# Moving the softmax reciprocal and normalisation of an attention unit one pipeline slot later

## The chip, the cores and the metric

The kernel runs on one core of a Trainium2 chip. The metric is the device time of one execution in microseconds. Before the change it is 779.41 us, the median of 3 runs (779.39 to 780.11).

## What is computed

The reference is one transformer layer with adaptive layer norm on 2 x 1024 tokens of width 256: a modulated layer norm, attention with 16 query heads and 4 key/value heads of width 128, rotary embedding and a causal window of 64 keys, a gated residual, a second modulated norm, and a feed-forward part with 8 experts of which each token takes its best 2. What matters here is the attention:

```python
scores = jnp.einsum('bhqd,bhkd->bhqk', q, k) / np.sqrt(HD)
scores = jnp.where(allowed[None, None], scores, -jnp.inf)   # j <= i and i - j <= 64
weights = jax.nn.softmax(scores, axis=-1)
out = jnp.einsum('bhqk,bhkd->bhqd', weights, v)
```

## The kernel before

The attention is cut into 64 units. A unit is 128 tokens by the 4 query heads that share one key/value head; its windowed scores fill one PSUM bank of 128 x 512. One unit goes through the engines as follows. TensorE adds a mask and the score products (`scores`, L600 to L631). VectorE takes the negated row maximum of the four 128-column groups (`row_max`, L1170 to L1175). ScalarE forms four exponentials and their row sums (L840). VectorE takes the reciprocal of the 128 x 4 row sums (L1207). GpSimd multiplies the 128 x 512 exponentials by it (L1366, `probs`). TensorE transposes the four blocks into the bank `t_ps` (`transposed`, L633 to L641); ScalarE and VectorE split the transposed block into two f16 parts (L826, L1190, tile `pT`). TensorE multiplies by the values (`attend`, L643), the two engines split that result too (L833, L1198, tile `att`), and TensorE projects it (`project`, L659).

The order of the work is written out by hand, with no planner: every engine walks the same list of slots (`slot_list`, k from -10 to 81), and in slot k each takes a fixed sequence of pieces that belong to units k, k-1, k-2 and k-3. Engines meet through semaphores alone. TensorE's program for slot k (L677 to L689) is this:

```python
scores(k)
for e in RING.get(k, ()): entry(e)
transposed(k - 1)      # waits for s_normalized of unit k - 1 (L634)
attend(k - 2)
project(k - 3)
```

Beside the units, a "ring" of projections runs through two PSUM banks: in each slot one query projection for a later unit, and in many slots a second entry (keys, values, transposed norms, router). An entry that is a query or key is rotated. ScalarE writes the swapped halves into `zrot` (L817, L818), VectorE takes the bank times the cosine into `arot` (`take`, L1079), GpSimd multiplies `zrot` by the sine (L1375), and GpSimd (L1361), or in some slots VectorE (L1107), adds the two. ScalarE and VectorE then split the sum into two f16 parts (L873 and `low`, L1112). GpSimd adds in slot k the entry of slot k-1, which VectorE has taken from its bank in slot k.

VectorE has two orders in a slot (L1182 to L1213). A slot is "crowded" when its own ring list or that of the slot before has two entries. In a crowded slot VectorE first takes the entries of slot k-1, then the row maximum of unit k, then the split of `pT` for unit k-2 and that of `att` for unit k-3. In a slot that is not crowded it does `pT`, row maximum, `att`, and only then takes the entry. In both, the reciprocal of unit k follows and waits for ScalarE's exponentials of the same unit, and behind it stand the rotation, the `low` splits and what else the slot holds (norm statistics and applications, residuals, router steps). GpSimd's slot is: add of the entry of slot k-1, `probs` of unit k, sine product of the entry of slot k, then norm powers, residual pieces, and the writes of rows by indirect DMA (L1351). Of the 64 unit slots, 15 are not crowded: 18, 34, 48 to 54 and 58 to 63; in ten of them (18, 34, 48 to 54, 58) there is one query to take and to add.

After the last unit come the loading and splitting of the experts' weights, the router's last steps, and a loop of 39 expert tiles.

Of the kernel before, what the change touches and what calls it, by code (L numbers as in the profile page):

```python
# [20 lines left out]
P = 128  # L21
# [24 lines left out]
UNITS = HALVES * PER_HALF  # L46
# [69 lines left out]
def layer_kernel(nc, x, wq, bq, wk, bk, wv, bv, wo, bo, w_gate, w1, w3, w2, c_t, wmod,  # L116
# [8 lines left out]
    with ExitStack() as ctx:  # L125
# [40 lines left out]
        exps = sb("exps", [P, 2, 4, P], f32)  # L166
        probs = sb("probs", [P, 2, 4, P], f32)
# [26 lines left out]
        row_sum = sb("row_sum", [P, 2, 4], f32)  # L194
        inv_sum = sb("inv_sum", [P, 2, 4], f32)
# [114 lines left out]
        s_exped = sem("exped")  # L310
# [640 lines left out]
        def _(dve):  # L951
# [225 lines left out]
            for k in slot_list():  # L1177
                if k == FIRST_SLOT + 1:
                    modulation_and_biases()
                    split_wk()  # L1180

                crowded = max(len(RING.get(k, ())), len(RING.get(k - 1, ()))) > 1  # L1182
                if crowded:
                    for e in RING.get(k - 1, ()):
                        take(e)
                    row_max(k)
                if 0 <= k - 2 < UNITS:
                    u = k - 2
                    dve.wait_ge(s_pT_hi, u + 1)
                    S_(pT[:, u % 2, 1, :], t_ps[:, :], P_SCALE, pT[:, u % 2, 0, :], ALU.mult, ALU.subtract  # L1190
                       ).then_inc(s_pT_lo, 1)
                if not crowded:
                    row_max(k)
                if 0 <= k - 3 < UNITS:
                    u = k - 3
                    g = u // HALF % NKV
                    dve.wait_ge(s_att_hi, u + 1)
                    S_(att[:, u % 2, 1].rearrange("p h n -> p (h n)"), o_ps[:, :],  # L1198
                       bias_c[:, NQ + NKV + g:NQ + NKV + g + 1],
                       att[:, u % 2, 0].rearrange("p h n -> p (h n)"), ALU.add, ALU.subtract  # L1200
                       ).then_inc(s_att_lo, 1)
                if not crowded:
                    for e in RING.get(k - 1, ()):
                        take(e)
                if 0 <= k < UNITS:
                    dve.wait_ge(s_exped, k + 1)
                    V.reciprocal(inv_sum[:, k % 2, :], row_sum[:, k % 2, :]).then_inc(s_summed, 1)  # L1207
                for e in RING.get(k - 1, ()):
                    if e in ON_VECTOR:
                        rotate(e)  # L1210
                for e in RING.get(k - 2, ()):
                    if e in SPLIT_AT:
                        low(e)  # L1213
                if k == -8:
                    split_wv()
                if k in (-7, -6):
                    split_wq(k + 7)
                if -5 <= k < -1:
                    split_wo(k + 5)
                if k == FIRST_SLOT:  # L1220
                    statistics(0)
                    normalize(0)
                elif k in NORM_AT:
                    statistics(NORM_AT[k])
                elif k - 1 in NORM_AT and k - 1 != FIRST_SLOT:
                    normalize(NORM_AT[k - 1])
                if -1 <= k < 9:
                    if k == -1:
                        dve.wait_ge(s_wide_taken, 4)
                        dve.wait_ge(s_small_in, SMALL_IN)  # L1230
                    form_gates(k + 1)
                if (h := tail_at(k, 17)) is not None:
                    residual(h, 0)
                if (h := tail_at(k, 19)) is not None:
                    residual(h, 1)
                if (h := tail_at(k, 22)) is not None:
                    modulate(h)
                if (h := tail_at(k, 25)) is not None and h < HALVES - 1:
                    dve.wait_ge(s_pay_hi, h + 1)
                    V.tensor_tensor(pay[:, :, E:2 * E], xn[:, :, :], pay[:, :, 0:E], ALU.subtract  # L1240
                                    ).then_inc(s_pay_lo, 1)
                if (h := tail_at(k, 28)) is not None:
                    gate_choice(h)
                if (h := tail_at(k, 29)) is not None:
                    second_choice(h)
                if (h := tail_at(k, 31)) is not None:
                    placing(h)
                if (h := tail_at(k, 32)) is not None:
                    gate_weights(h)
                for n in SPLIT_X.get(k, ()):  # L1250
                    if n in VECTOR_X:
                        split_expert(n)
# [73 lines left out]
        def _(pool):  # L1326
# [28 lines left out]
            for k in slot_list():  # L1355
                for e in RING.get(k - 1, ()):
                    if e in ON_POOL:
                        a, r = arot[:, SPLIT_AT[e] % NA, :], ROPED_AT[e]
                        pool.wait_ge(s_turned, r + 1)
                        pool.wait_ge(s_ring_freed, NTH[e] + 1)  # L1360
                        Q.tensor_tensor(a, a, zrot[:, r % NZ, :], ALU.add).then_inc(s_rotated_pool, 1)  # L1361
                if 0 <= k < UNITS:
                    pool.wait_ge(s_summed, k + 1)
                    if k >= 2:
                        pool.wait_ge(s_probs_t, k - 1)
                    Q.tensor_tensor(probs[:, k % 2], exps[:, k % 2],  # L1366
                                    inv_sum[:, k % 2, :].unsqueeze(2).to_broadcast([P, 4, P]), ALU.mult
                                    ).then_inc(s_normalized, 1)
                for e in RING.get(k, ()):
                    if e in ROPED_AT:  # L1370
                        r = ROPED_AT[e]
                        half = (e[1] if e[0] == "k" else e[1] // PER_HALF) % 2
                        z = zrot[:, r % NZ, :]
                        pool.wait_ge(s_swapped, r + 1)
                        Q.tensor_tensor(z, z, sin_s[:, half * 512:(half + 1) * 512], ALU.mult  # L1375
                                        ).then_inc(s_turned, 1)
                if k == -5:
                    pool.wait_ge(s_wq_lo, 2 * EC)
                    Q.memset(valx[:, :, 0, :], 0.0).then_inc(s_pool_ready, 1)
                if k in NORM_AT:  # L1380
                    rsqrt(NORM_AT[k])
                if 9 <= k % (2 * PER_HALF) < 9 + TILES and 0 <= k < UNITS:
                    b = k // (2 * PER_HALF)
                    t = b * TILES + k % (2 * PER_HALF) - 9
                    if t == b * TILES:
                        pool.wait_ge(s_gates_ready, 1)
                        pool.wait_ge(s_normed, 2 * b + 2)
                    Q.tensor_tensor(x_s[:, t, :], x_s[:, t, :], ga_bo[:, b, :], ALU.add).then_inc(s_residual, 1)
                if k == PER_HALF * (HALVES - 1) + 24:
                    for i, rows in enumerate((pay, pay_again)):  # L1390
                        pool.wait_ge(s_pay_hi, HALVES + i)
                        Q.tensor_tensor(rows[:, :, E:2 * E], xn[:, :, :], rows[:, :, 0:E], ALU.subtract
                                        ).then_inc(s_pay_lo, 1)
                for n in SPLIT_X.get(k, ()):
                    if n in POOL_X:
                        at = X_ORDER[n] // 3 * PER_X + X_ORDER[n] % 3 * 2048
                        pool.wait_ge(s_expert_scaled, POOL_X.index(n) + 1)
                        Q.tensor_tensor(region[:, at + 1024:at + 2048], xst(n), region[:, at:at + 1024],
                                        ALU.subtract).then_inc(s_expert_lo_pool, 1)

                for d, c, tiles in ((32, 0, (0, 1)), (33, 0, (2, 3)), (34, 1, (0, 1)), (35, 1, (2, 3))):
                    if (h := tail_at(k, d)) is not None and h < HALVES - 1:
                        if tiles[0] == 0:
                            set_places(h, c, pay)
                        route(h, c, pay, tiles)
                if k == PER_HALF * (HALVES - 1) + 32:
                    set_places(HALVES - 1, 0, pay)
                    set_places(HALVES - 1, 1, pay_again)
                    route(HALVES - 1, 0, pay, range(HALF))
                    route(HALVES - 1, 1, pay_again, range(HALF))  # L1410
# [72 lines left out]
```

## Time and profile before

| quantity | value |
|---|---|
| time, median of 3 runs | 779.41 us (779.39 to 780.11) |
| span of the profiled execution | 779.1 us |
| VectorE (DVE) busy | 573.1 us, 74% |
| TensorE (PE) busy | 593.0 us, 76% |
| ScalarE (ACT) busy | 447.6 us, 57% |
| GpSimd (POOL) busy | 416.4 us, 53% |
| row maxima of units 0 and 63 start at | 55.70 us and 488.67 us |

The profiled execution has no time of its own beside its span; the span is 0.3 us below the median, so what lies around it is small. Times in rows are microseconds from the start of the span, and an engine's busy time counts an instruction that is blocked by another engine's access as busy. The end of a VectorE instruction lies some 0.08 us behind the start of the next when both run back to back, so the step from start to start is what an instruction costs there.

### The profile page before, as it was taken

Reading aid. Unit: us, or ns where it says so; the run is one execution under the profiler, and the core shown is the slowest. Engines: PE = TensorE matmul, PEld = TensorE weight load, DVE = VectorE, ACT = ScalarE, POOL = GpSimd, SP = SyncE. Lnnn points to the kernel's source line nnn. Section 1 sums busy time; section 2 is a strip of 40 time slices with the busy share of each in tenths; the row PEclk is TensorE's granted clock in tenths of the full one; section 3 lists DMA queues with packets and bytes.
Section 4 is the critical chain, followed back from the end, with each engine's and each line's share of the span. In section 5 each row is a group of like instructions: output and inputs, shape, how many; then the busy total and the mean of one; then the engine's idle time right before and its main releaser. Section 6 shows DMA issues by size and latency. Waiting matters only on the chain.

```text
span 779.1 us, 13645 instructions
## 1 busy us (share of the span) xinstructions
PE 593.0 (76%) x4211; PEld 398.1 (51%) x4245; DVE 573.1 (74%) x945; ACT 447.6 (57%) x1095; POOL 416.4 (53%) x336
## 2 busy tenths in 40 slices
PE   3946998799896777898876897620599999999900
PEld 3423665466574555575554575420366666666600
DVE  5788999889989999989999977998333333333336
ACT  3757788788696667697665676663133333333331
POOL 1477678787586678588777662475022222222224
PEclk9978899999999999999998799855799999999975
DMA  8710020000010001110000035563111111111163
GB/s 327 229 42 1 1 55 1 1 1 1 13 36 1 1 15 41 24 33 1 1 28 29 1 109 190 167 222 104 55 49 51 53 52 48 53 52 52 45 189 134
DMA packets 35061, 48.93 MB, mean 63 GB/s; under 512 B 5309, under 2 KB 26175, under 8 KB 34752
## 3 DMA queue, kind: packets, MB, share of 16 engines
q1 hardware_dynamic: 31600, 39.85, 16.3%
q0 software_dynamic: 3408, 8.41, 3.0%
q8 instruction: 28, 0.46, 0.2%
q14 instruction: 25, 0.20, 0.1%
HBM read 32.63 MB, written 12.60 MB: 58 GB/s over the span
## 4 chain that ended last, share of the span: by engine, by line
DVE 35%; PE 33%; ACT 12%; issue 9%; POOL 3%; DMA 3%; SPq 3%; POOLq 0%; ACTq 0%; DVEq 0%
ACT exps L840 8%; DVE q_s L1112 6%; DVE neg_max L1174 4%; DVE arot L1079 3%; PE score L511 3%; PE o_ps L511 3%; PE o_ps L512 3%; PE o_ps L513 3%; PE t_ps L725 2%; PE score L512 2%; PE score L513 2%; PE y L511 2%; PE y L512 2%; PE y L513 2%; POOL routed L1351 2%
## 5 line engine op out<-in xcount | busy, mean ns | idle before, releaser
L840 ACT ACTIVATE exps<-score,neg_max 128x128 f32<-128x128 f32 x256 | 90.6, 367 | 102.6 <-DVE neg_max L1174 102.6
L1375 POOL TENSOR_TENSOR zrot<-zrot,sin_s 128x512 f32<-128x512 f32 x80 | 122.1, 1535 | 23.1 <-ACT zrot L818 23.1
L1366 POOL TENSOR_TENSOR probs<-exps,inv_sum 128x512 f32<-128x512 f32 x64 | 88.1, 1377 | 72.9 <-DVE inv_sum L1207 72.8
L1414 POOL DMA_INDIRECT results<-q_s,hT x39 | 38.4, 985 | 160.1 <-ACT q_s L917 160.1
L1361 POOL TENSOR_TENSOR arot<-arot,zrot 128x512 f32<-128x512 f32 x65 | 86.2, 1328 | 50.2 <-DVE arot L1079 48.9
L511 PE MATMUL ring<-hT,region 128*128 128x512 f16 x160 | 65.8, 411 | 55.8 <-DVE arot L1079 49.2
L672 PE MATMUL y<-region,att 128*128 128x256 f16 x768 | 100.6, 284 | 2.0 <-DVE att L1198 2.0
L672 PEld LDWEIGHTS y<-region,att 128*128 128x128 f16 x768 | 78.4, 102 | 14.5 <-DVE att L1198 2.3
L911 ACT ACTIVATE q_s<-t_ps 128x512 f16<-128x512 f32 x39 | 23.3, 597 | 103.0 <-PE t_ps L725 102.9
L1302 DVE SCALAR_TENSOR_TENSOR q_s<-y,q_s 128x512 f32<-128x512 f32 x39 | 27.0, 691 | 60.9 <-PE y L513 60.9
L1287 DVE TENSOR_TENSOR q_s<-t_ps,q_s 128x512 f16<-128x512 f32 x39 | 27.0, 692 | 60.6 <-ACT q_s L911 60.6
L1112 DVE TENSOR_TENSOR q_s<-arot,q_s 128x512 f16<-128x512 f32 x64 | 71.2, 1114 | 0.0
L512 PE MATMUL ring<-hT,region 128*128 128x512 f16 x160 | 65.8, 411 | 0.0
L513 PE MATMUL ring<-hT,region 128*128 128x512 f16 x160 | 65.5, 410 | 0.0
L1079 DVE SCALAR_TENSOR_TENSOR arot<-ring,bias_c,region 128x512 f32<-128x512 f32 x80 | 58.5, 743 | 7.6 <-ACT zrot L818 7.1
L817 ACT ACTIVATE zrot<-ring,bias_c 64x512 f32<-64x512 f32 x80 | 54.8, 685 | 6.2 <-PE ring L513 4.3
L640 PE MATMUL t_ps<-ident_f,probs 128*128 128x128 f32 x256 | 40.9, 284 | 21.9 <-DVE pT L1190 21.6
L511 PEld LDWEIGHTS ring<-hT,region 128*128 128x128 f16 x160 | 16.4, 103 | 78.1 <-DVE arot L1079 57.4
L818 ACT ACTIVATE zrot<-ring,bias_c 64x512 f32<-64x512 f32 x80 | 54.5, 681 | 1.0
L840 ACT ACTIVATION_READ_ACCUMULATOR exps<-score,neg_max 128x1 f32 x256 | 52.2, 204 | 0.0
L640 PEld LDWEIGHTS t_ps<-ident_f,probs 128*128 128x128 f32 x256 | 30.5, 146 | 37.0 <-issue 31.5
L628 PE MATMUL score<-region,q_s 128*128 128x128 f16 x256 | 47.1, 222 | 2.2 <-DVE q_s L1112 0.6
(205 smaller groups left out, 1705.1 us busy)
## 6 DMA issues: line engine op xcount, KB each, us to landing
hT<-routed SPq DMA_DIRECT2D x39, 128.5 KB, 2.0
region<-results SPq DMA_DIRECT2D x16, 256.0 KB, 5.7
region<-region SPq DMA_DIRECT2D x12, 256.0 KB, 4.3
stage<-in_w SPq DMA_DIRECT2D x6, 512.0 KB, 5.0
hT<-in_w SPq DMA_DIRECT2D x6, 512.0 KB, 5.3
arot<-in_w SPq DMA_DIRECT2D x6, 512.0 KB, 3.7
q_s<-in_w SPq DMA_DIRECT2D x6, 512.0 KB, 4.3
x_s<-in_x SPq DMA_DIRECT2D x4, 512.0 KB, 7.1
```

What stands on the lines that cost most here:

```text
L511: mm(out_ap, lhs(0), rhs(0), start=first, stop=False)
L512: mm(out_ap, lhs(0), rhs(1), start=False, stop=False)
L513: return mm(out_ap, lhs(1), rhs(0), start=False, stop=last)
L640: last = nc.tensor.transpose(t_ps[:, j * P:(j + 1) * P], probs[:, k % 2, j, :], ident_f[:, :])
L672: last = mm(cols, att[:, k % 2, sa, n, :], wo_s[:, sw, g * HG + n, :], start=(g == 0 and n == 0 and i == 0 and u % 2 == 0), stop=(g == 3 a ...
L817: A(z[0:64], bank[64:P, :], ACT.Identity, bias=bias_c[64:P, col:col + 1])
L840: last = A(exps[:, k % 2, j, :], score[k % 2][:, j * P:(j + 1) * P], ACT.Exp, bias=neg_max[:, k % 2, j:j + 1], accum_out=row_sum[:, k % 2, ...
L1079: last = S_(arot[:, SPLIT_AT[e] % NA, :], bank[:, :], bias_c[:, col:col + 1], cos_s[:, half * 512:(half + 1) * 512], ALU.add, ALU.mult)
L1112: V.tensor_tensor(lo, src, hi, ALU.subtract).then_inc(s_split_lo, 1)
L1361: Q.tensor_tensor(a, a, zrot[:, r % NZ, :], ALU.add).then_inc(s_rotated_pool, 1)
L1366: Q.tensor_tensor(probs[:, k % 2], exps[:, k % 2], inv_sum[:, k % 2, :].unsqueeze(2).to_broadcast([P, 4, P]), ALU.mult).then_inc(s_normali ...
L1375: Q.tensor_tensor(z, z, sin_s[:, half * 512:(half + 1) * 512], ALU.mult).then_inc(s_turned, 1)
```

## The change

In slot k VectorE now takes the reciprocal of unit k-1 in place of unit k, and earlier in the slot: directly behind the row maximum of unit k (in a crowded slot behind row maximum and `pT`), ahead of the `att` split. It still waits for the exponentials of its own unit, k-1. GpSimd in slot k forms `probs` of unit k-1 in place of unit k, at the same place in its slot. TensorE's and ScalarE's programs are the same.

```diff
                 if not crowded:
                     row_max(k)
+                if 0 <= k - 1 < UNITS:
+                    u = k - 1
+                    dve.wait_ge(s_exped, u + 1)
+                    V.reciprocal(inv_sum[:, u % 2, :], row_sum[:, u % 2, :]).then_inc(s_summed, 1)
                 if 0 <= k - 3 < UNITS:
...
                 if not crowded:
                     for e in RING.get(k - 1, ()):
                         take(e)
-                if 0 <= k < UNITS:
-                    dve.wait_ge(s_exped, k + 1)
-                    V.reciprocal(inv_sum[:, k % 2, :], row_sum[:, k % 2, :]).then_inc(s_summed, 1)
...
-                if 0 <= k < UNITS:
-                    pool.wait_ge(s_summed, k + 1)
-                    if k >= 2:
-                        pool.wait_ge(s_probs_t, k - 1)
-                    Q.tensor_tensor(probs[:, k % 2], exps[:, k % 2],
-                                    inv_sum[:, k % 2, :].unsqueeze(2).to_broadcast([P, 4, P]), ALU.mult
+                if 0 <= k - 1 < UNITS:
+                    u = k - 1
+                    pool.wait_ge(s_summed, u + 1)
+                    if u >= 2:
+                        pool.wait_ge(s_probs_t, u - 1)
+                    Q.tensor_tensor(probs[:, u % 2], exps[:, u % 2],
+                                    inv_sum[:, u % 2, :].unsqueeze(2).to_broadcast([P, 4, P]), ALU.mult
                                     ).then_inc(s_normalized, 1)
```

## Rows read from the trace of the kernel before

**Rows 1.** The waits: engine, line waited for, us in total, times, longest.
```profile
DVE inv_sum L1207 <- ACT exps L840: 27.4, 64, 2.8
```

**Rows 2.** The windows: us, then busy us (count) of PE, PEld, DVE, ACT, POOL, clock, DMA.
```profile
95.00:110.00 15.00, 14.89 (x124) 11.16 (x125) 13.94 (x22) 13.49 (x35) 11.55 (x8) 1.00 0.28 70
...
390.00:443.00 53.00, 39.66 (x283) 27.72 (x287) 50.43 (x73) 31.97 (x91) 38.34 (x33) 0.87 0.06 21
```

**Rows 3.** The timeline of VectorE: slot 6 (crowded) and the next row maximum.
```profile
98.86 0.68 DVE L1174 TENSOR_REDUCE neg_max<-score 128x4 f32<-128x512 f32 x1
99.45 0.68 DVE L1190 SCALAR_TENSOR_TENSOR pT<-t_ps,pT 128x512 f16<-128x512 f32 x1
100.05 0.74 DVE L1198 SCALAR_TENSOR_TENSOR att<-o_ps,bias_c,att 128x512 f16<-128x512 f32 x1
101.11 0.18 DVE L1207 RECIPROCAL inv_sum<-row_sum 128x4 f32<-128x4 f32 x1 [0.32 <-ACT exps L840]
101.20 0.66 DVE L1112 TENSOR_TENSOR q_s<-arot,q_s 128x512 f16<-128x512 f32 x1
101.78 1.53 DVE L1019 SCALAR_TENSOR_TENSOR gates<-xn 128x512 f32<-128x512 f32 x1
...
104.61 0.68 DVE L1174 TENSOR_REDUCE neg_max<-score 128x4 f32<-128x512 f32 x1
```

**Rows 4.** The timeline of GpSimd in slot 6.
```profile
98.77 1.27 POOL L1361 TENSOR_TENSOR arot<-arot,zrot 128x512 f32<-128x512 f32 x1
101.37 1.40 POOL L1366 TENSOR_TENSOR probs<-exps,inv_sum 128x512 f32<-128x512 f32 x1 [1.33 <-DVE inv_sum L1207]
102.73 1.72 POOL L1375 TENSOR_TENSOR zrot<-zrot,sin_s 128x512 f32<-128x512 f32 x1
```

**Rows 5.** The timeline of TensorE: the transposes of slots 6 and 23.
```profile
101.12 0.60 PE L640 MATMUL t_ps<-ident_f,probs 128*128 128x128 f32 x4
...
213.38 0.63 PE L640 MATMUL t_ps<-ident_f,probs 128*128 128x128 f32 x4
```

**Rows 6.** The timeline, row maxima: of units 0, 5, 23, 24 and 63.
```profile
55.70 0.69 DVE L1174 TENSOR_REDUCE neg_max<-score 128x4 f32<-128x512 f32 x1 [0.26 <-PE score L630]
...
93.10 0.68 DVE L1174 TENSOR_REDUCE neg_max<-score 128x4 f32<-128x512 f32 x1
...
211.96 0.67 DVE L1174 TENSOR_REDUCE neg_max<-score 128x4 f32<-128x512 f32 x1
...
217.08 0.69 DVE L1174 TENSOR_REDUCE neg_max<-score 128x4 f32<-128x512 f32 x1
...
488.67 0.67 DVE L1174 TENSOR_REDUCE neg_max<-score 128x4 f32<-128x512 f32 x1
```

**Rows 7.** The timeline of slots that are not crowded: row maxima of units 48 and 55, and slots 49 and 50.
```profile
390.57 0.68 DVE L1174 TENSOR_REDUCE neg_max<-score 128x4 f32<-128x512 f32 x1
...
399.69 0.74 DVE L1079 SCALAR_TENSOR_TENSOR arot<-ring,bias_c,region 128x512 f32<-128x512 f32 x1
...
400.58 1.26 POOL L1361 TENSOR_TENSOR arot<-arot,zrot 128x512 f32<-128x512 f32 x1 [0.49 <-DVE arot L1079]
...
406.95 4.50 DVE L1112 TENSOR_TENSOR q_s<-arot,q_s 128x512 f16<-128x512 f32 x1
...
408.64 1.04 POOL L1366 TENSOR_TENSOR probs<-exps,inv_sum 128x512 f32<-128x512 f32 x1
...
443.22 0.68 DVE L1174 TENSOR_REDUCE neg_max<-score 128x4 f32<-128x512 f32 x1
```

**Rows 8.** The transposes of slot 53 in the timeline, and the window behind them.
```profile
427.68 1.08 PE L640 MATMUL t_ps<-ident_f,probs 128*128 128x128 f32 x4 [3.67 <-DVE pT L1190]
...
430.00:433.00 3.00, 3.00 (x15) 2.02 (x14) 3.00 (x3) 2.76 (x5) 3.00 (x3) 0.50 0.00 0
```

**Rows 9.** The timeline of GpSimd behind the last unit.
```profile
491.17 1.04 POOL L1366 TENSOR_TENSOR probs<-exps,inv_sum 128x512 f32<-128x512 f32 x1 [4.11 <-DVE inv_sum L1207]
493.01 1.05 POOL L1345 COPY pay<-tok_s 128x4 int32<-128x4 int32 x1 [0.80 <-issue]
```

## The prediction

> **What bounds the kernel now.** I read the page's busy shares, then the waits, then the windows, then the timeline of single slots. The 64 unit slots run from 55.70 to 488.67 [rows 6], 433 of the 779 us, and only they hold what is moved. The waits show the cost that the change goes for: VectorE idles 27.4 us ahead of the 64 reciprocals, for the exponentials [rows 1]. In the windows the reader is to see that VectorE is nearly always busy (13.94 of 15 us), and that where two projections share the slot TensorE is so too (14.89 of 15); later, in the slots with one projection, TensorE has room, and there its clock averages 0.87 [rows 2].
>
> In slot 6, counted from its row maximum, VectorE does row maximum and pT in 0.60 each, then att; it waits 0.32, takes the reciprocal at 2.25, then a `low` that ends at 3.00; the next operation with both inputs in SBUF lasts 1.53 instead of 0.66, because GpSimd's `probs` is running: it holds until 102.77, and the operation ends 0.54 behind that [rows 3, 4]. So VectorE pays twice, for the wait and for `probs` lying beside its SBUF work. TensorE's transposes run at 2.26, of the unit before, whose `probs` was ready long ago, and the next row maximum comes 3.49 behind them [rows 3, 5].
>
> **What the change takes away and adds, step by step.** The wait for the exponentials is satisfied a slot early, so the 0.32 goes; the reciprocal itself (0.18, some 0.10 in step) stays. It now stands ahead of att, so att, `low` and the rest are 0.10 later and 0.32 earlier.
>
> *The new loop.* TensorE in slot k transposes unit k-1 ahead of the scores of unit k+1. Until now nothing of slot k was needed for it. Now it needs the reciprocal behind row maximum k, which needs the scores of unit k. That closes a ring: row maximum and pT 0.60 + 0.60, reciprocal 0.18, hand-over 0.08 (101.29 to 101.37), `probs` 1.04 when nothing holds it up (the 1.40 in slot 6 is 1.04 behind the `low` that it met) [rows 3, 4, 7], so the transposes come at 2.50; then 3.49 to the next row maximum in slot 6 and 3.70 in slot 23 [rows 3, 5, 6]. A crowded slot can't be shorter than 6.0 to 6.2 us; I take 6.2. Before, 15 crowded slots are shorter, from 5.12 (slot 23) to 6.01: nos. 5, 6, 7, 9, 15, 16, 19, 23, 24, 39, 40, 42, 43, 56, 57; slot 5 (93.10 to 98.86) and slot 23 stand in the rows [rows 3, 6]. They add up to 83.2; 15 x 6.2 is 93.0. **+9.8 us**, firm, since the ring is made of dependences.
>
> *Slots that are not crowded, with a query.* Here GpSimd adds the rotated query before `probs`, and VectorE takes it only behind row maximum 0.60, reciprocal 0.10 and att 0.66. The take starts at 1.36, the add 0.89 behind its start (399.69 to 400.58) at 2.25; `low`, no longer behind a reciprocal that waits, starts first and keeps the add off to 2.66; add 1.26, `probs` 1.04: transposes at 5.0 [rows 3, 7]. With 3.5 to the next row maximum the slot is 8.5. There are ten (18, 34, 48 to 54, 58), 69.8 us in all before, of which seven lie between 390.57 and 443.22, 7.52 each [rows 7]; ten at 8.5 are 85. **+15.2 us.**
>
> *The clock in these ten.* In slot 6 two projections lie between scores and transposes and are done at 2.26; one is done at some 1.2, and TensorE then waits 3.8 for `probs`. Where it now waits 3.67 us the transposes behind take 1.08 instead of 0.60, and the next window has the lower level, 1.2 GHz [rows 5, 8]. A half-speed stretch costs half its length once transposes to scores are on the path. The mean of 0.87 in the seven slots means 26% of the time at the low level, 2 us in a slot of 7.52, so 1.0 us a slot; bounds 0 and 3 us (6 us at the low level; slot 53 has it at 427.68 and still in the window to 433.0). **+10 us.** The Trainium skill ("TensorE: Matmul & The Clock Gate", the part on the clock gate) says that the slow clock is what an idle array falls back to and that activity releases it; the row agrees, and by that rule longer waits in each of the ten slots speak against the change.
>
> *The other 38 slots* last 433.0 - 83.2 - 69.8 = 280.0 us, 7.4 each, paced by VectorE. `probs` now runs from 1.46 to 2.50, beside pT's end and att, which don't meet it (0.68 and 0.74 always). The first SBUF operation waits to 2.50 and ends at 3.08 (3.00 before, -0.08), but the second is free: it ends at 3.66 where it ended at 4.46. That is 0.8 less when the second is such an operation, nothing or 0.1 more when it is norm statistics or a take. A third operation can still meet the sine product, which starts behind ScalarE's swap at 3.7 as before. Some of the gain stops at the floor of 6.2. I take 0.65 a slot: **-24.7 us**. Bounds: +3 (only the 0.08) and -44 (all at 6.2). The Trainium skill ("SBUF — State Buffer", Who interferes with whom) has it that such a VectorE instruction and a GpSimd one exclude each other for a whole instruction, whoever starts first. By that rule VectorE waits for one instruction at most, and the term is as above; the 4.50 us of slot 50 [rows 7] spans an add, a `probs` and a sine product, so it can be three. By the row, every further slot of that kind would add 3.8 us; two more would take back a third of the gain. I go by single waits and keep this for the high end.
>
> *Other queues.* ScalarE: the exponentials of unit k+1 need the `probs` of unit k-1, at 2.50 of slot k, more than 4 us early: nothing. GpSimd's sine product, residual piece and row writes stood behind `probs` and still do, with their inputs later than it: nothing in crowded slots; if GpSimd had no room it would show in the add. SP waits for none of the moved steps. Behind the last unit, `probs` of 63 moves into slot 64 ahead of the row places and row writes that started at 493.01 [rows 9]; with pT of slot 64 and the reciprocal ahead of it, it ends near 495.1, and the copy behind it is 1 to 2 us later: **+1.3**. Bounds 0 and 3.
>
> **Sum:** +9.8 +15.2 +10 -24.7 +1.3 = +11.6. On the profiled span, 779.1, that is 790.7; the median stands 0.3 higher: **791.0 us**.
>
> **Rivals.**
> *Faster: VectorE stays the pace-setter.* If the gain in the 38 slots comes near its bound (third operations escape the sine product as well) and the clock costs nothing: +9.8 +15.2 +1.3 -44 = -18, 762 us. For it: VectorE is the busiest engine of the stage and every slot of over 6.9 us has two or three SBUF operations. Against: the ring's floor. Also here, if `low` does not get ahead of the add, ten slots are 0.4 shorter. Chance 0.19.
> *No change:* the clock term is nothing and the rest cancels, +1.6, or with 1.5 us more gain, 779.4. The wait does go, so "does nothing" is only this cancelling. Chance 0.06.
> *Slower, as forecast:* 784 to 803. Chance 0.60. The point from which it turns slower is the arrival of `probs` on TensorE: it decides in each slot that VectorE alone would finish in under 6.2 (8.5 where not crowded).
> *Much slower: clock and starving.* The ten slots each pay 3 us for the clock, +30 in place of +10, or five more VectorE operations sit behind three of GpSimd's (+19): about +31, 811 us. For it: slots 50 and 53 [rows 7, 8]. Against: once TensorE is on the path it also works more steadily. Chance 0.15.
>
> **Numbers.** Predicted 791.0. The range of 8 in 10 goes from 771, half way into the faster case, to 810, the edge of the worst. About 0.2% (1.6 us) is what a measurement of this kernel can tell from no change; faster 0.19, same 0.06, slower 0.75.
>
> **What would show it.** In the waits, 27.4 us of VectorE for the exponentials should be gone, and TensorE's transposes should wait for GpSimd's `probs` in most slots, tens of us in all, with VectorE's row maximum waiting for the scores. Slot 6 should last 6.0 to 6.2, with its transposes at 2.5; the seven slots from unit 48 to 55 together 60 to 75 us instead of 52.65, with a clock below 0.87. VectorE's second SBUF operation should be near 0.66 us. I am wrong if slots 5, 6, 23 keep their 5.1 to 5.8 us (then the ring isn't there), if the seven slots stay under 55 us, or if the 38 others lose more than 1 us each.

## The result and the profile after

The changed kernel takes 810.55 us (median of 4 runs, 809.61 to 811.77) against 779.53 for the kernel before on the same chip (779.39 to 780.11): 1.0383 times as long, 95% interval 1.0354 to 1.0411. The profiled run is the one of 811.77 us. Its span is 809.9 us, 30.8 more than that of before. In this run 1.9 us lie outside the span, not the 0.3 that the section on the kernel before takes; the difference of the two spans holds without it.

The waits of the changed kernel (same columns as [rows 1]). The wait of VectorE for the exponentials is gone from the list; the two new ones are TensorE's for `probs` and VectorE's for the scores behind it.
```profile
PE t_ps L640 <- POOL probs L1368: 82.6, 48, 4.1
...
DVE neg_max L1174 <- PE score L630: 60.4, 40, 6.5
```

The row maxima of units 0, 6, 7, 48, 55, 60 and 63, against [rows 3, 6, 7]:
```profile
55.36 0.69 DVE L1174 TENSOR_REDUCE neg_max<-score 128x4 f32<-128x512 f32 x1 [0.27 <-PE score L630]
...
95.79 0.69 DVE L1174 TENSOR_REDUCE neg_max<-score 128x4 f32<-128x512 f32 x1 [0.97 <-PE score L630]
...
101.88 0.69 DVE L1174 TENSOR_REDUCE neg_max<-score 128x4 f32<-128x512 f32 x1 [0.97 <-PE score L630]
...
390.27 0.68 DVE L1174 TENSOR_REDUCE neg_max<-score 128x4 f32<-128x512 f32 x1
...
462.64 0.69 DVE L1174 TENSOR_REDUCE neg_max<-score 128x4 f32<-128x512 f32 x1 [2.52 <-PE score L630]
...
496.25 0.69 DVE L1174 TENSOR_REDUCE neg_max<-score 128x4 f32<-128x512 f32 x1 [0.35 <-PE score L630]
...
517.73 0.69 DVE L1174 TENSOR_REDUCE neg_max<-score 128x4 f32<-128x512 f32 x1 [2.01 <-PE score L630]
```
From unit 0 to unit 63 the slots take 462.37 us, where they took 432.97: 29.4 of the 30.8 us. The stretch behind row maximum 63 is 1.74 longer and the one ahead of row maximum 0 is 0.34 shorter. Row maxima are a good ruler for such a kernel, so every run below is told in the same four sums of slot lengths, in us:

| kernel | median | 15 short crowded slots | ten uncrowded with a query | slots 59 to 62 | 34 other crowded | of the ten: slots 48 to 54 |
|---|---|---|---|---|---|---|
| before | 779.53 | 83.15 | 69.80 | 23.19 | 256.83 | 52.65 |
| after | 810.55 | 92.63 | 104.18 | 26.97 | 238.59 | 72.37 |

In slot 6 the reader is to see the ring. TensorE is through with its two projections at 98.35, and `probs` comes at the same moment; the transposes stand 2.55 behind the row maximum, and the next row maximum 3.54 behind them. VectorE, which set the pace before, now idles 0.97 ahead of the row maxima of units 6 and 7. The operations behind att, 1.11 and 0.68, are the two that took 0.66 and 1.53 in [rows 3]. VectorE, GpSimd and TensorE in slot 6 of the timeline:
```profile
96.40 0.68 DVE L1190 SCALAR_TENSOR_TENSOR pT<-t_ps,pT 128x512 f16<-128x512 f32 x1
97.00 0.17 DVE L1197 RECIPROCAL inv_sum<-row_sum 128x4 f32<-128x4 f32 x1
97.08 0.72 DVE L1202 SCALAR_TENSOR_TENSOR att<-o_ps,bias_c,att 128x512 f16<-128x512 f32 x1
97.72 1.11 DVE L1112 TENSOR_TENSOR q_s<-arot,q_s 128x512 f16<-128x512 f32 x1
98.76 0.68 DVE L1019 SCALAR_TENSOR_TENSOR gates<-xn 128x512 f32<-128x512 f32 x1
...
97.24 1.04 POOL L1368 TENSOR_TENSOR probs<-exps,inv_sum 128x512 f32<-128x512 f32 x1 [1.22 <-DVE inv_sum L1197]
...
98.34 0.66 PE L640 MATMUL t_ps<-ident_f,probs 128*128 128x128 f32 x4
```

Slot 49 is one of the ten that are not crowded, from its row maximum at 401.03 to the next at 411.55 (6.16 before). TensorE has nothing to do for 4.04 us, until the take, the add and `probs` are through; and then its projection of the attention result, 12 products that take 1.47 in a full-speed slot, needs 2.34 for ten of them. VectorE, GpSimd and TensorE in slot 49:
```profile
402.37 0.74 DVE L1079 SCALAR_TENSOR_TENSOR arot<-ring,bias_c,region 128x512 f32<-128x512 f32 x1
...
411.55 0.69 DVE L1174 TENSOR_REDUCE neg_max<-score 128x4 f32<-128x512 f32 x1 [3.20 <-PE score L630]
...
403.25 1.57 POOL L1362 TENSOR_TENSOR arot<-arot,zrot 128x512 f32<-128x512 f32 x1 [3.53 <-DVE arot L1079]
404.79 1.49 POOL L1368 TENSOR_TENSOR probs<-exps,inv_sum 128x512 f32<-128x512 f32 x1
...
406.33 0.66 PE L640 MATMUL t_ps<-ident_f,probs 128*128 128x128 f32 x4 [4.04 <-POOL probs L1368]
...
408.06 2.34 PE L672 MATMUL y<-region,att 128*128 128x256 f16 x10
```
The windows of that slot (columns of [rows 2]; the number behind GpSimd's busy time and count is the granted clock), and the one of slots 48 to 54:
```profile
404.00:406.00 2.00, 0.00 (x0) 0.00 (x0) 1.34 (x2) 1.29 (x2) 2.00 (x2) 1.00 0.00 0
406.00:406.50 0.50, 0.17 (x1) 0.17 (x2) 0.00 (x0) 0.00 (x0) 0.50 (x2) 1.00 0.00 0
406.50:407.00 0.50, 0.50 (x6) 0.43 (x6) 0.00 (x0) 0.00 (x0) 0.50 (x1) 0.87 0.00 0
407.00:408.00 1.00, 1.00 (x6) 0.76 (x5) 0.34 (x1) 0.60 (x1) 0.84 (x2) 0.50 0.00 0
408.00:410.00 2.00, 2.00 (x12) 1.39 (x11) 0.35 (x1) 0.69 (x1) 1.63 (x2) 0.50 0.18 66
410.00:411.00 1.00, 1.00 (x11) 0.80 (x10) 0.00 (x0) 0.00 (x0) 0.00 (x0) 0.86 0.37 132
...
390.27:462.64 72.37, 45.19 (x282) 30.64 (x284) 41.33 (x72) 33.46 (x91) 39.43 (x34) 0.81 0.04 16
```
TensorE resumes at 406.33 at 2.4 GHz, falls to 1.2 GHz within the next microsecond, and has 2.4 GHz again within the one from 410. With 0.13 us at the low level in the second half-microsecond, 3.0 to 410.0 and 0.28 behind it, some 3.4 us of this slot are at half speed, and half of that, 1.7 us, is what it costs when all of it lies between the transposes and the next row maximum.

### The profile page after: what moved, and what is told of

Read it like the earlier page. It is cut to its first block, busy times and chain, and to the rows that moved or that the text cites. A ratio compares the mean times of both kernels' runs of the same rounds, so it can differ in the third digit from the quotient of the medians.

```text
span 809.9 us, 13645 instructions
## 1 busy us (share of the span) xinstructions
PE 598.6 (74%) x4211; PEld 402.9 (50%) x4245; DVE 547.9 (68%) x945; ACT 450.2 (56%) x1095; POOL 386.8 (48%) x336
## 4 chain that ended last, share of the span: by engine, by line
PE 43%; DVE 24%; issue 11%; POOL 11%; DMA 3%; ACT 3%; SPq 3%; POOLq 0%; DVEq 0%; ACTq 0%
PE y L672 7%; POOL probs L1368 4%; PE o_ps L511 3%; PE o_ps L512 3%; PE o_ps L513 3%; DVE q_s L1112 3%; POOL arot L1362 3%; PE t_ps L640 3%; PE score L511 3%; DVE arot L1079 2%; DVE neg_max L1174 2%; PE t_ps L725 2%; PE score L513 2%; PE score L512 2%; DVE att L1202 2%
## 5 line engine op out<-in xcount | busy, mean ns | idle before, releaser
L1377 POOL TENSOR_TENSOR zrot<-zrot,sin_s 128x512 f32<-128x512 f32 x80 | 108.7, 1363 | 78.6 <-ACT zrot L818 77.6
L1362 POOL TENSOR_TENSOR arot<-arot,zrot 128x512 f32<-128x512 f32 x65 | 89.2, 1373 | 65.8 <-DVE arot L1079 64.4
L672 PE MATMUL y<-region,att 128*128 128x256 f16 x768 | 110.4, 301 | 1.0 <-DVE att L1202 1.0
L640 PE MATMUL t_ps<-ident_f,probs 128*128 128x128 f32 x256 | 44.1, 297 | 82.6 <-POOL probs L1368 82.6
L1368 POOL TENSOR_TENSOR probs<-exps,inv_sum 128x512 f32<-128x512 f32 x64 | 71.3, 1114 | 60.8 <-DVE inv_sum L1197 60.7
L672 PEld LDWEIGHTS y<-region,att 128*128 128x128 f16 x768 | 83.2, 108 | 18.6 <-DVE att L1202 1.5
L511 PE MATMUL ring<-hT,region 128*128 128x512 f16 x160 | 62.7, 392 | 30.3 <-DVE arot L1079 24.7
L1174 DVE TENSOR_REDUCE neg_max<-score 128x4 f32<-128x512 f32 x64 | 44.0, 687 | 60.6 <-PE score L630 60.4
L1112 DVE TENSOR_TENSOR q_s<-arot,q_s 128x512 f16<-128x512 f32 x64 | 66.5, 1041 | 0.0
L513 PE MATMUL ring<-hT,region 128*128 128x512 f16 x160 | 62.9, 393 | 0.0
L512 PE MATMUL ring<-hT,region 128*128 128x512 f16 x160 | 62.9, 393 | 0.0
L1190 DVE SCALAR_TENSOR_TENSOR pT<-t_ps,pT 128x512 f16<-128x512 f32 x64 | 43.6, 681 | 14.3 <-ACT pT L826 14.3
```

The source lines that it names most:

```text
L511: mm(out_ap, lhs(0), rhs(0), start=first, stop=False)
L512: mm(out_ap, lhs(0), rhs(1), start=False, stop=False)
L513: return mm(out_ap, lhs(1), rhs(0), start=False, stop=last)
L640: last = nc.tensor.transpose(t_ps[:, j * P:(j + 1) * P], probs[:, k % 2, j, :], ident_f[:, :])
L672: last = mm(cols, att[:, k % 2, sa, n, :], wo_s[:, sw, g * HG + n, :], start=(g == 0 and n == 0 and i == 0 and u % 2 == 0), stop=(g == 3 a ...
L1112: V.tensor_tensor(lo, src, hi, ALU.subtract).then_inc(s_split_lo, 1)
```

## The experiments

The theory, T: two rings through in-order queues. In each slot TensorE's transposes stand ahead of the next scores and now need a `probs` made behind the present row maximum; and where the slot isn't crowded, take and add stand ahead of that `probs`, TensorE idles and its low clock falls on the ring. The main rivals: the time comes from VectorE and GpSimd alone, which hold each other up in another pattern (R1); and the slow clock is an effect that costs nothing (R2), as it may have been before. All intervals are 95% ones of the ratio to the kernel before. In the diffs a parenthesis stands for a whole block that is only moved.

**e1: `probs` ahead of the add on GpSimd.** In every slot GpSimd forms `probs` first and adds the rotated entry behind it.

```diff
+                (block of probs of unit k - 1)
                 for e in RING.get(k - 1, ()):
                     if e in ON_POOL: (add)
-                (block of probs of unit k - 1)
```

> The changed kernel with GpSimd's slot turned round: probs of unit k-1 ahead of the add of the entry of slot k-1. Ring theory (the time was lost because TensorE's transposes, ahead of the next scores, wait for probs, and in the ten uncrowded query slots probs stands behind take and add): there the transposes come at 0.60 + 0.18 + 0.08 + 1.04 = 2.0 us behind the row maximum in place of 5.1, the ten slots fall from 104 us to about 70, the short crowded slots stay at 6.1, and the time is 776 to 782 us. Rival (the loss is VectorE and GpSimd keeping each other off SBUF, or VectorE starving): the same operations still meet, the ten slots change by less than 1 us each, 800 us or more.

Measured: 796.19 us (793.62 to 798.46), 1.0196 (1.0162 to 1.0230). The ten slots fall from 104.18 to 66.29, as the ring has it; but the 34 other crowded slots rise from 238.59 to 262.88, which the expectation had missed. Slot 30 shows how. The add ran from 0.23 behind the row maximum (262.20 against 261.97) in the changed kernel; here it stands behind a `probs` that waits for the reciprocal and starts at 2.44 (271.72 against 269.28). There it lands beside VectorE's own rotation and splits, and operations that took 0.68 in the changed kernel take 1.75. VectorE, then GpSimd, in slot 30 of this kernel:
```profile
272.23 1.75 DVE L1112 TENSOR_TENSOR q_s<-arot,q_s 128x512 f16<-128x512 f32 x1
273.91 1.75 DVE L1112 TENSOR_TENSOR region<-arot,region 128x512 f16<-128x512 f32 x1
...
270.72 1.04 POOL L1362 TENSOR_TENSOR probs<-exps,inv_sum 128x512 f32<-128x512 f32 x1 [3.62 <-DVE inv_sum L1197]
271.72 1.72 POOL L1370 TENSOR_TENSOR arot<-arot,zrot 128x512 f32<-128x512 f32 x1
273.40 1.71 POOL L1377 TENSOR_TENSOR zrot<-zrot,sin_s 128x512 f32<-128x512 f32 x1
```
So in slot 30 a step moved on GpSimd has two prices, its place in the ring and what it then lies beside. That this is what all 34 slots pay is the question of e8.

**e8: `probs` first only in slots that are not crowded.** It splits the two effects of e1.

```diff
+                if not crowded: (block of probs of unit k - 1)
                 for e in RING.get(k - 1, ()):
                     if e in ON_POOL: (add)
-                (block of probs of unit k - 1)
+                if crowded: (block of probs of unit k - 1)
```

> The changed kernel with probs of unit k-1 ahead of the add on GpSimd only where the slot is not crowded. Run e1 took 38 us out of the ten slots and gave 24 back in the 34 other crowded ones. If those 24 are the add standing behind probs in crowded slots, this keeps the gain alone: ten slots 66 us, the 34 others 238 to 240 us, 771 to 777 us. If they come instead from what the quicker ten slots set off, the 34 others stay above 255 us and the time is 790 us or more.

Measured: 776.46 us (10 runs, 773.03 to 782.34), 0.9970 (0.9944 to 0.9996). The ten slots take 65.36. The 34 others take 244.30, against 262.88 in e1: most of what e1 lost there comes from the add behind `probs` in crowded slots, though the sum stays 4 above the 240 that was expected, in a profiled run that is the longest of the ten, 782.34. With the add no longer ahead of `probs` in the ten slots the whole loss against the kernel before is gone, although the short crowded slots (94.13 instead of 83.15) and slots 59 to 62 (26.96 instead of 23.19) still pay.

**e2: TensorE kept busy while it waits.** Only the clock is touched: in front of the wait for `probs` TensorE multiplies 14 times (in slots 59 to 63, 8 times) into the bank that the transposes overwrite.

```diff
-                pe.wait_ge(s_normalized, k + 1)
                 ...
+                for _ in range(WARM.get(k + 1, 0)):
+                    mm(t_ps[:, :], ident_b[:, :], masks[:, 0, :], start=True, stop=True)
+                pe.wait_ge(s_normalized, k + 1)
```

> The changed kernel with TensorE given work that nothing uses while it waits for probs: 14 extra matmuls of 128x512 (about 0.22 us each at the high level) in each of the ten uncrowded query slots and 8 in slots 59 to 63, into the bank that the transposes then overwrite. Clock theory (of the 34 us that the ten slots gained, some 18 are TensorE at 1.2 GHz behind its wait, and 5 to 7 more in slots 60 to 62): granted clock near 1.0 in these slots, transposes to next row maximum 3.5 us in place of 5.3, time 785 to 790 us. Rival (the wait for probs is all, the clock is beside the path): 808 to 812 us.

Measured: 791.30 us (787.31 to 792.79), 1.0120 (1.0083 to 1.0157), 19 us less than the changed kernel for more work. The ten slots go from 104.18 to 86.06, slots 59 to 62 from 26.97 to 21.97; the short crowded slots, which have no such products, take 0.9 more. There the edit changes only the order of two waits: the one for `probs` now stands behind the one for `pT`, and the transposes start 2.64 behind the row maximum instead of 2.55. The windows of slots 48 to 54, the transposes and the projection of slot 49, and the next row maximum in this kernel:
```profile
388.35:448.35 60.00, 53.90 (x377) 33.85 (x383) 41.37 (x73) 33.51 (x91) 38.89 (x34) 1.00 0.06 19
...
402.02 0.66 PE L643 MATMUL t_ps<-ident_f,probs 128*128 128x128 f32 x4 [1.02 <-POOL probs L1371]
...
403.17 1.47 PE L675 MATMUL y<-region,att 128*128 128x256 f16 x12
...
405.57 0.69 DVE L1177 TENSOR_REDUCE neg_max<-score 128x4 f32<-128x512 f32 x1 [1.53 <-PE score L631]
```
The transposes come no earlier (5.30 behind the row maximum of 396.72, as in the changed kernel), so the gain is all behind them, where R2 expects none: 3.55 to the next row maximum instead of 5.22. It is so in all ten: the transposes stand within 0.02 of where they stood, and the next row maximum 3.54 or 3.55 behind them, where it was 5.01 to 6.17. The clock costs 18.1 us in the ten slots, 1.8 each, and 5.0 in slots 59 to 62. What is left, 8.61 a slot, is the ring by itself.

**e12: the same in the kernel before.** If a low clock costs something only on the path, the kernel before must not gain. Eight products into the free score bank, behind the ring's entries, in the ten slots and in slots 59 to 62.

```diff
                 for e in RING.get(k, ()): entry(e)
+                if k in WARM:
+                    pe.wait_ge(s_exped, k)
+                    for _ in range(8):
+                        mm(score[(k + 1) % 2][:, :], ident_b[:, :], masks[:, 0, :], start=True, stop=True)
```

> The kernel before with 8 extra matmuls of 128x512 (1.7 us at the high level) in each of the ten uncrowded query slots and in slots 59 to 62, ahead of the wait of the transposes, into the score bank that is free. The same slots of the kernel before have their low clock too (0.87 over slots 48 to 54). If the clock costs only where transposes and scores are on the path, as the change made them, the clock rises and the time stays: 775 to 783 us, the ten slots within 3 us of 69.8. Rival (the low clock costs in any order): the ten slots lose 5 us or more, 773 us or less.

Measured: 780.61 us (10 runs, 779.59 to 781.83), 1.0005 (0.9983 to 1.0026). The clock of the stretch is 1.00 instead of 0.87 [rows 2], and the time is the same. The seven slots alone take 50.03 us in this profile and 52.65 before; that is not the clock's doing, since they take 50.00 in e7 too, at a clock of 0.89: in both, the two splits of 4.5 us in slots 50 and 52 are missing. The window of slots 48 to 54 in this kernel:
```profile
390.00:443.00 53.00, 46.53 (x351) 30.85 (x350) 47.99 (x77) 33.44 (x99) 38.98 (x34) 1.00 0.06 21
```

**e4: the scores of the next unit ahead of the transposes.** This cuts the ring on TensorE and touches neither VectorE nor GpSimd.

```diff
-                if 0 <= k < UNITS: scores(k)
+                if k == 0: scores(0)
                 for e in RING.get(k, ()): entry(e)
+                if 0 <= k and k + 1 < UNITS: scores(k + 1)
                 transposed(k - 1)
```

> The changed kernel with TensorE's scores of unit k+1 issued in slot k ahead of the transposes of unit k-1. Ring theory: the row maximum of unit k+1 no longer waits for probs of unit k-1; crowded slots fall under 6.1, the uncrowded query slots are set by transposes at 5.1, the two pT splits and the row maximum, 6.9 to 7.5 us each instead of 10.4 (-30 us), slots 59 to 62 lose 4 us: 760 to 772 us, under the kernel before. Rival (what costs is the late probs as such, whatever TensorE's order): 795 us or more.

Measured: 764.67 us (763.09 to 765.97), 0.9795 (0.9770 to 0.9820), 46 us less than the changed kernel and 2% less than the kernel before. Slot 23 is back from 6.07 to 5.00. The ten slots take 67.75 and slots 59 to 62 take 20.35. The 15 short slots come down less, to 89.60 from 92.63 (83.15 before): eleven are under 6 us again, but slots 7, 16, 19 and 43 take 6.65, 7.38, 8.73 and 6.89. In slot 19 TensorE has waited 3.79 for `probs` and then takes 2.60 for the projection's twelve products; whether that is the cause was not tried. The row maxima of units 24 and 25, `probs`, the last score product and the transposes in slot 24 of this kernel:
```profile
212.78 0.68 DVE L1176 TENSOR_REDUCE neg_max<-score 128x4 f32<-128x512 f32 x1
...
218.48 0.68 DVE L1176 TENSOR_REDUCE neg_max<-score 128x4 f32<-128x512 f32 x1
...
214.37 1.04 POOL L1370 TENSOR_TENSOR probs<-exps,inv_sum 128x512 f32<-128x512 f32 x1 [0.27 <-DVE inv_sum L1199]
...
216.81 0.22 PE L630 MATMUL score<-region,q_s 128*128 128x128 f16 x1
216.86 0.61 PE L640 MATMUL t_ps<-ident_f,probs 128*128 128x128 f32 x4
...
376.93:427.65 50.72, 38.68 (x271) 27.42 (x273) 40.77 (x73) 32.77 (x91) 38.08 (x33) 0.84 0.06 22
```
The scores are done 1.4 us before VectorE comes to them, and the transposes, behind them, hold nobody up. The last line is the window of slots 48 to 54: the clock is still 0.84, nearly as low as the 0.81 of the changed kernel, and the stretch takes 50.72 instead of 72.37. VectorE and GpSimd have the same programs in both kernels and are busy about as long in the stretch: 40.77 and 38.08 us here, 41.33 and 39.43 in the changed kernel. So nearly all of the 21.65 us between the two is idle time of both engines and not time in which they hold each other up, and that rules R1 out for these slots.

**e7: the same TensorE order in the kernel before**, the diff of e4 applied to it, as the control for e4.

> The kernel before with the scores of unit k+1 ahead of the transposes of unit k-1 and nothing else, as a control for e4. If e4 gains because it opens the ring that only the change closed, this is worth little, since VectorE waits only 3.6 us in all for scores before: 775 to 782 us. If the order on TensorE is a gain by itself and the change is none: 760 to 768 us.

Measured: 782.85 us (10 runs, 781.65 to 786.23), 1.0053 (1.0031 to 1.0075). The order of TensorE alone gains nothing, it loses 0.5%. Under this order the change itself is worth 782.85 - 764.67 = 18 us.

**e3 and e5: the reciprocal earlier, to shorten the ring.** e3 puts the block of the reciprocal at the very start of the slot, ahead of the takes of a crowded slot and of the row maximum. e5 puts it between row maximum and `pT` in crowded slots only.

```diff
+                (e3: block of the reciprocal of unit k - 1)
                 crowded = max(len(RING.get(k, ())), len(RING.get(k - 1, ()))) > 1
                 if crowded:
                     for e in RING.get(k - 1, ()): take(e)
                     row_max(k)
+                    (e5: block of the reciprocal of unit k - 1)
                 (pT)
                 if not crowded: row_max(k)
-                (block of the reciprocal of unit k - 1)
+                (e5: the same block, if not crowded)
```

> The changed kernel with the reciprocal of unit k-1 at the very start of VectorE's slot k, ahead of the takes and of the row maximum of unit k. Ring theory: probs no longer depends on the scores of unit k, so crowded slots lose their floor of 6.1 us and go back to 5.1 to 5.9 (-9 us), slots 59 to 62 too (-4 to -6), and the ten uncrowded query slots stay at 10 or more, since probs still stands behind take and add there: 788 to 796 us. Rival (the floor comes from somewhere else, for instance GpSimd's order): crowded slots stay at 6.1, 805 us or more.

> The changed kernel with the reciprocal of unit k-1 directly behind the row maximum in crowded slots too, ahead of pT. Ring theory: the ring of crowded slots is shorter by one pT split, 0.60 us, but the transposes still stand behind the slot's projections, which end about 2.4 us behind the row maximum where there are two; the 15 short slots fall from 92.6 us to 84 to 88, the 34 others by 0 to 5, the ten uncrowded ones not at all: 797 to 805 us. Rival (the 6.1 us are something else that fits by chance): the short slots stay at 6.1 or take 0.1 more, 810 us or more.

Measured: e3 797.01 us (795.78 to 798.55), 1.0216 (1.0191 to 1.0242); e5 802.44 us (802.00 to 804.40), 1.0298 (1.0267 to 1.0330). In e5 the short crowded slots lose 5.0 and the 34 others 2.6, so `probs` is on the ring there. e3 lies 1 us above what was expected: its short slots take 87.52, hardly less than the 87.59 of e5. In five of them (5, 6, 7, 19, 43) TensorE's own two projections now set the start of the transposes, 2.39 behind the row maximum, in place of `probs`; in slots 15 and 16 TensorE still waits for `probs`. Slots 59 to 62 give back 6.6 in e3, and the ten slots stay at 103.6, since there the reciprocal was never late, the take was.

**e9 and e11: the parts that paid, together.** e9 is e4 with e8; e11 is e9 with e5.

> Run e4 and run e8 together: scores of unit k+1 ahead of the transposes of unit k-1, and probs ahead of the add in uncrowded slots. Ring theory: the ten slots, 68 us in e4 with transposes at 5.0, are then set by VectorE, 56 to 63 us, the rest as in e4: 752 to 762 us. Rival (in e4 VectorE already set them): 763 us or more.

> Run e9 with the reciprocal ahead of pT in crowded slots as well (run e5). If what is left of the ring in e9 still counts in crowded slots, up to 5 us less than e9: 756 to 760 us. If VectorE and the projections set every crowded slot there, no change: 760 to 764 us.

Measured: e9 761.50 us (759.92 to 763.99), 0.9783 (0.9745 to 0.9821); e11 755.89 us (755.57 to 757.65), 0.9699 (0.9673 to 0.9725), the fastest of all, 3.0% under the kernel before and 55 us under the changed one. In e9 the ten slots hold at 66.90 where the expectation reckoned with less: slot 51 alone takes 10.34, its row maximum at 394.30 and the next at 404.64, and in it a split of VectorE takes 4.23 beside three instructions of GpSimd. The intervals of e9 and e4 overlap, so e8's part is not shown to be worth anything once the scores stand ahead. e5's part is, by 5.6 us.

The sums of all runs, in us (each from one profiled run):

| kernel | median | 15 short | ten | 59 to 62 | 34 others |
|---|---|---|---|---|---|
| e1 probs first | 796.19 | 91.59 | 66.29 | 26.96 | 262.88 |
| e8 probs first, uncrowded | 776.46 | 94.13 | 65.36 | 26.96 | 244.30 |
| e2 TensorE kept busy | 791.30 | 93.53 | 86.06 | 21.97 | 240.18 |
| e12 before, kept busy | 780.61 | 83.17 | 68.38 | 23.21 | 257.53 |
| e4 scores ahead | 764.67 | 89.60 | 67.75 | 20.35 | 238.79 |
| e7 before, scores ahead | 782.85 | 86.92 | 67.17 | 24.23 | 254.92 |
| e3 reciprocal first | 797.01 | 87.52 | 103.61 | 20.33 | 235.87 |
| e5 reciprocal before pT | 802.44 | 87.59 | 103.74 | 26.98 | 235.98 |
| e9 = e4 + e8 | 761.50 | 89.39 | 66.90 | 20.33 | 235.51 |
| e11 = e9 + e5 | 755.89 | 88.63 | 66.02 | 20.35 | 232.30 |

## Why the prediction was right in its direction and wrong in its sizes

The sum was +11.6 us, the spans differ by 30.8. Term by term, by the sums of slots and, for the clock, by e2:

| term of the prediction | predicted | measured |
|---|---|---|
| new loop, 15 short crowded slots | +9.8 | +9.5 |
| ten uncrowded slots, without the clock | +15.2 | +16.3 |
| clock in these ten | +10 | +18.1 |
| gain in the 38 others: 34 crowded | -22.1 | -18.2 |
| gain in the 38 others: slots 59 to 62 | -2.6 | +3.8 |
| end and start | +1.3 | +1.4 |

The lines of -22.1 and -2.6 are the prediction's -24.7, shared out by number of slots.

**The loop was right.** All but one of the 15 short slots are 6.07 to 6.10 long where 6.0 to 6.2 had been worked out, with transposes at 2.53 to 2.55 (2.50); in e4, which cuts the loop, eleven of them fall below 6 us again. The sum is nearer than it should be: 1.3 of the 9.5 is the one exception, slot 42 with 7.40, where GpSimd's add runs late and `probs` starts only at 2.32 and lasts 1.48. At 6.09 in each slot the term is 8.2. The ten slots without the clock take 8.61 where 8.5 had been worked out: transposes at 5.06 in the mean, and 3.55 behind them. All the signs named beforehand are there: the wait of 27.4 gone, TensorE waiting 82.6 for `probs` and VectorE 60.4 for scores, slots 48 to 54 at 72.37 with a clock of 0.81, and the second SBUF operation of slot 6 at 0.68.

**The step that failed is the clock's, "1.0 us a slot".** It took the time at the low level from the mean clock of the seven slots of before, 2 us in each [rows 2], and halved it. But that was the clock of a TensorE that was on no path and waited 3.67 in only one of the slots shown [rows 8]. Once the transposes come behind a wait of 4 us in every slot, the low stretch is 3.4 us (slot 49) and lies wholly between transposes and scores: 1.8 us a slot by e2, 8.1 more in all. The bounds of 0 and 3 held it; the value within them was wrong. e12 shows how little a clock read off the path tells: there taking the low level away brings nothing that can be told (1.0005, with 0.9983 as the lower end). The Trainium skill ("TensorE: Matmul & The Clock Gate", the part on the clock gate) says that an idle array falls back to the slow clock and that activity releases the fast one; by that rule products that nobody needs must bring 2.4 GHz back, and e2's clock of 1.00 and its 19 us agree.

**The second miss is slots 59 to 62.** They were counted among the 38 that gain 0.65 each, and are themselves uncrowded slots in which the same loop holds: TensorE waits 1.99 for `probs`, falls to 1.2 GHz and takes 2.77 for the projection's twelve products. TensorE and its windows in slot 60 of the changed kernel:
```profile
498.20 0.66 PE L640 MATMUL t_ps<-ident_f,probs 128*128 128x128 f32 x4 [1.99 <-POOL probs L1368]
...
499.65 2.77 PE L672 MATMUL y<-region,att 128*128 128x256 f16 x12
...
499.00:500.00 1.00, 1.00 (x7) 0.74 (x6) 0.66 (x3) 1.00 (x3) 0.00 (x0) 0.51 0.96 339
500.00:502.00 2.00, 2.00 (x12) 1.38 (x11) 1.36 (x2) 0.58 (x1) 0.00 (x0) 0.50 1.02 376
```
Slots 60 to 62 take 7.16 each, and 5.49 to 5.50 in e2: the clock costs 1.67 in each of the three, 5.0 in all, and without it the four would have gained 1.2. So the clock cost 23.1 us where 10 were put down, and these 13.1 us are the larger part of the 19.2 by which the sum is too small; most of the rest is the gain in the crowded slots.

**The gain in the crowded slots was 0.54 a slot instead of 0.65**, 3.9 us less. The mechanism is there: of the 97 VectorE splits, rotations and gate operations (L1112, L1107, L1019) between the row maxima of units 0 and 63, 47 took over 1.3 us before and 16 take that now. Of the shortfall 2.7 us is one slot, 36, which is 9.03 long where it was 6.33, and in which a split takes 3.99 us, the kind of stall of [rows 7]. VectorE, then GpSimd, in slot 36 of the changed kernel:
```profile
306.66 0.72 DVE L1202 SCALAR_TENSOR_TENSOR att<-o_ps,bias_c,att 128x512 f16<-128x512 f32 x1
307.29 3.99 DVE L1112 TENSOR_TENSOR q_s<-arot,q_s 128x512 f16<-128x512 f32 x1
...
307.23 1.28 POOL L1362 TENSOR_TENSOR arot<-arot,zrot 128x512 f32<-128x512 f32 x1
308.45 1.05 POOL L1368 TENSOR_TENSOR probs<-exps,inv_sum 128x512 f32<-128x512 f32 x1
309.45 1.28 POOL L1377 TENSOR_TENSOR zrot<-zrot,sin_s 128x512 f32<-128x512 f32 x1
```
GpSimd's add starts 0.06 ahead of the split, and the split ends 0.55 behind the third instruction. The prediction weighed this kind of stall against the Trainium skill ("SBUF — State Buffer", Who interferes with whom), by which one side waits for the other's instruction, whoever starts first. The 1.11 of slot 6 fits a single wait; slot 36 doesn't, and there the measurement decides. The remaining 1.2 us were not followed up.

**The rivals.** The time fell on the figure of the much slower case, 811 us, and a little above the range's upper end of 810, but that is partly luck. Of its two mechanisms only the clock is there, with 18.1 us in the ten slots where that case had 30; the rest of the way comes from slots 59 to 62 and the smaller gain, which it did not name. Single VectorE operations of over 3 us behind GpSimd's were three before and are one now, where starving wanted five more. The faster case, 762 us, is nearly what the change gives with the loop cut (e4). Its reason, that VectorE sets the pace and gains from a `probs` beside `pT` and att, agrees with that, but e4 was not taken apart further.

## What to carry to other kernels

When a producer is moved a slot later, read the in-order queue of its consumer: if the next unit's first step stands behind it there, a ring closes and sets a floor to every slot. Move the first step ahead in that queue in the same edit (here from 1.0383 to 0.9795). Price a low TensorE clock only where TensorE's work is on the path, and there by what it waits in each slot, not by the mean clock of a stretch in which it had slack.

## What was not expected of the hardware

- **The clock can fall after the idle time.** In slot 49 the granted clock is 1.00 while TensorE does nothing (404 to 406), still 1.00 when the transposes start, and 0.50 from 407 on, while it works without a gap. It is not always so: in slot 53 of the kernel before it is 0.63 from 427.00 to 427.68, while TensorE still waits, and the transposes run at the low level from their start [rows 8]. The window of that wait (columns of [rows 2]):
```profile
427.00:427.68 0.68, 0.00 (x0) 0.03 (x1) 0.68 (x2) 0.00 (x0) 0.66 (x1) 0.63 0.00 0
```
  So a full-speed row of an idle stretch does not say at what level the work behind it will run.
- **The same low level is free or dear.** At 0.87 it cost nothing that can be told in the kernel before (e12: 1.0005); at 0.81 in the changed kernel it is worth 1.8 us a slot. With the loop cut the seven slots take 50.72 us at 0.84 (e4), but what the level costs there was not tried.
- **An add that starts 2.2 us later costs VectorE 1.07 us in each of two operations** (e1, slot 30: 1.75 instead of 0.68). Both engines then take about 1.7 us for each instruction, as if they took turns; beside three instructions of GpSimd in a row, as in slot 36, VectorE's split ended only behind the third. Which of the two patterns sets in was not tried by itself.
